# A directional convolution on one core: one halved matmul in the first tile, and the half taps of every seventh step given out singly

**Profile.** The page is one execution under the profiler, slowest core; times in us unless marked ns, Lnnn a source line. Parts: engine busy times, 40 slices in busy tenths (PEclk is TensorE's granted clock), DMA queues, the critical chain, the costliest instruction groups (busy, mean ns, idle before and its releaser), DMA issues.

```text
span 2234.2 us, 28732 instructions
## 1 busy us (share of the span) xinstructions
PE 2179.8 (98%) x10768; PEld 2019.8 (90%) x10768; DVE 2067.8 (93%) x2234; ACT 1841.2 (82%) x2762; POOL 1977.7 (89%) x857
## 2 busy tenths in 40 slices
PE   1999999999999999999999999999999999999998
PEld 1999999999999999999999999999999999999998
DVE  7999999999999999999999999999999999999896
ACT  5979888798887978889788787988879888897775
POOL 5889898899988988899998988989989998998985
PEclk9999999999999999999999999999999999999999
DMA  6245363443725337254362634536354372543424
GB/s 182 49 83 122 50 114 93 89 102 52 158 47 108 91 58 157 34 108 99 63 144 34 123 88 78 125 50 113 94 92 98 61 162 34 107 100 50 99 34 75
DMA packets 47083, 202.13 MB, mean 90 GB/s; under 512 B 3040, under 2 KB 7136, under 8 KB 45664
## 3 DMA queue, kind: packets, MB, share of 16 engines
q0 software_dynamic: 30192, 94.97, 26.1%
q1 hardware_dynamic: 16752, 105.34, 18.3%
HBM read 104.88 MB, written 146.80 MB: 113 GB/s over the span
## 4 chain that ended last, share of the span: by engine, by line
PE 88%; DVE 8%; ACT 2%; issue 1%; DMA 0%; POOL 0%; SPq 0%; DVEq 0%; ACTq 0%
PE psum L922 88%; DVE psum L775 3%; DVE products L702 2%; DVE psum L784 1%; DVE psum L702 1%; ACT psum L587 1%; ACT psum L555 1%; DVE acc L724 1%; ACT hid L569 0%; DMA acc<-x 0%; DVE acc L756 0%; POOL hlo L332 0%; DVE fields L807 0%; DVE part_sums L794 0%; DVE mean_b L678 0%
## 5 line engine op out<-in xcount | busy, mean ns | idle before, releaser
L587 ACT ACTIVATE psum<-psum,bias,rstd 128x448 f32<-128x448 f32 x1792 | 1201.7, 694 | 345.8 <-PE psum L922 341.7
L922 PE MATMUL psum<-hhi,w_hi 128*128 128x448 f32 (+1 forms) x3600 | 1308.6, 364 | 46.6 <-ACT hhi L574 45.3
L363 POOL TENSOR_TENSOR acc<-acc,products 128x896 f32<-128x896 f32 x333 | 1164.5, 3497 | 183.8 <-DVE products L702 173.5
L922 PE MATMUL psum<-hhi,w_lo 128*128 128x448 f32 x3584 | 1307.0, 365 | 0.0
L922 PE MATMUL psum<-hlo,w_hi 128*128 128x448 f32 x3584 | 1016.0, 365 | 0.3 <-POOL hlo L332 0.3
L784 DVE SCALAR_TENSOR_TENSOR psum<-xn,dw_f,psum 128x896 f32<-128x896 f32 x768 | 882.9, 1150 | 72.4 <-ACT psum L559 66.7
L922 PEld LDWEIGHTS psum<-hhi,w_hi 128*128 128x128 f32 x3600 | 676.3, 188 | 102.7 <-issue 45.3
L922 PEld LDWEIGHTS psum<-hlo,w_hi 128*128 128x128 f32 x3584 | 673.1, 188 | 52.4 <-POOL hlo L332 0.9
L922 PEld LDWEIGHTS psum<-hhi,w_lo 128*128 128x128 f32 x3584 | 673.4, 188 | 51.4
L702 DVE TENSOR_TENSOR products<-psum,fields 128x896 f32<-128x896 f32 x555 | 602.6, 1086 | 18.4 <-ACT psum L587 16.0
L332 POOL TENSOR_TENSOR hlo<-hid,hhi 128x896 fp32r<-128x896 f32 x112 | 264.4, 2361 | 12.9 <-ACT hhi L574 12.9
(11 more groups left out here) (67 smaller groups left out, 448.5 us busy)
## 6 DMA issues: line engine op xcount, KB each, us to landing
out<-acc POOLq DMA_DIRECT2D x96, 896.0 KB, 7.7
out<-x SPq DMA_DIRECT2D x16, 3136.0 KB, 12.5
xpad<-x SPq DMA_DIRECT2D x30, 1568.0 KB, 15.0
out<-acc POOLq DMA_DIRECT2D x15, 448.0 KB, 5.6
acc<-x SPq DMA_DIRECT2D x4, 784.0 KB, 6.7
xpad<-pw_t SPq DMA_DIRECT2D x1, 2048.0 KB, 12.2
out<-products SPq DMA_DIRECT2D x2, 224.0 KB, 1.9
dw_f<-dw SPq DMA_DIRECT2D x1, 9.0 KB, 8.2
```

Source lines behind the costliest of these rows:

```text
L363: nc.gpsimd.tensor_tensor(a, a, p, ALU.add).then_inc(added_s, 1)
L587: nc.scalar.activation(m, m, ACT.Identity, bias=bias[ip][:, g, d:d + 1], scale=rstd[ip][:, g:g + 1]).then_inc(biased_s, 1)
L922: last = nc.tensor.matmul(maps(n0 * UNITS + q)[:, side, x0:x1], w[:, kk, col:col + P], h_part(h, t, nl, kk)[:, x0:x1], start=s == 0, stop= ...
```

**Old kernel.**

| | before |
|---|---|
| time, median of 3 runs | 2235.83 us (2235.17 to 2236.3) |
| the profiled execution's own time | 2235.95 us |
| its span | 2234.2 us |
| busy: TensorE matmul / weight load | 2179.8 (98%) / 2019.8 (90%) us |
| busy: VectorE / ScalarE / GpSimd | 2067.8 (93%) / 1841.2 (82%) / 1977.7 (89%) us |
| granted TensorE clock, mean | 0.999 |
| matmuls | 10768 |
| chain that ended last | PE 88%, DVE 8%, ACT 2%, issue 1% |

**Task.**

```python
# x: 16 x 256 x 56 x 56 float32
xg = group_norm(x, groups=32)
h = depthwise_conv3x3(xg, dw_weight)          # padding 1
h = gelu(h)
maps = einsum('bchw,oc->bohw', h, pw_weight) + pw_bias   # 256 -> 8*256 channels
maps = maps.reshape(B, 8, C, H, W)
out = zeros_like(x)
for i, (dx, dy) in enumerate(OFFSETS8):
    out = out + maps[:, i] * (roll(xg, shift=(dy, dx), axis=(-2, -1)) - xg)
return x + out
```

**Modification.** The matmul that was given out in two pieces in tile 4 of each image, with a width that differed from image to image, is whole. One matmul, in the third unit of the very first tile, is given out in two halves of 224 columns. The taps of the seventh step are given out half by half: the order is the same, but three halves instead of four lie between the products of units 6 and 7, two follow unit 7, and the last half stands behind the first product of the next tile.

```diff
+            def half_tap(n0, b0, c, j, g):
+                conv, ky, kx = conv_of(n0, c), *divmod(TAPS_DVE[j], 3)
+                if j == 0:
+                    dve.wait_ge(start_s, upto(START_OF, b0, c) + (g + 1))
+                else:
+                    dve.wait_ge(tap_s, upto(TAPS_OF, b0, c) + (2 * (j - 1) + g + 1))
...
             def tap(n0, b0, c, j):
...
-                if s == SINGLE:
-                    for g in range(HALVES):
...
             def body(n0, b0, last):
                 nonlocal stats
+                held = ()
                 for nl in range(STEPS):
                     t, par = nl % TILES, nl // TILES
-                    taps = iter(range(NT) if not (last and nl + 3 >= STEPS) else ())
+                    single = (nl + 3) % CSTEPS == SINGLE
+                    taps = iter(range(NT) if not single and not (last and nl + 3 >= STEPS) else ())
+                    half_taps = iter(itertools.product(range(NT), range(HALVES)) if single else ())
+
+                    def half_tap_next():
+                        for j, g in itertools.islice(half_taps, 1):
+                            half_tap(n0, b0, nl + 3, j, g)
 
                     def tap_next():
                         for j in itertools.islice(taps, 1):
                             tap(n0, b0, nl + 3, j)
+                        half_tap_next()
+                        half_tap_next()
...
                     first_product(n0, nl, 0)
+                    for j, g in held:
+                        half_tap(n0, b0, nl + 2, j, g)
+                    held = ()
                     first_product(n0, nl, 1)
...
                     kept_product(n0, nl, 6)
                     tap_next()
-                    tap_next()
-                    kept_product(n0, nl, 7)
-                    tap_next()
+                    if single:
+                        half_tap_next()
+                        kept_product(n0, nl, 7)
+                        half_tap_next()
+                        half_tap_next()
+                        held = tuple(half_taps)
+                    else:
+                        tap_next()
+                        kept_product(n0, nl, 7)
+                        tap_next()
...
-            CUT_AT = (4, 3, 0, 2)
-            CUT_WIDTH = (64, 64, 128, 128, 192, 192, 224, 224, 256, 256, 320, 320, 384, 384, 32, 32)
+            HALVED_FIRST = (0, 2, 0, 2)
...
                         cuts = (0, PX)
-                        if (t, u, side, s) == CUT_AT:
-                            cuts = (0, CUT_WIDTH[(n0 + nl) // TILES], PX)
+                        if (n0 + nl, u, side, s) == HALVED_FIRST:
+                            cuts = (0, PX // 2, PX)
```

More of the change, by code:

```diff
@@ L760, in last_tile @@
                                                 ALU.add).then_inc(final_s, 1)
+            def half_tap(n0, b0, c, j, g):
[4 more added lines that the diff above has]
+                    dve.wait_ge(tap_s, upto(TAPS_OF, b0, c) + (2 * (j - 1) + g + 1))
+                d = conv[:, g, :].rearrange("p (r c) -> p r c", c=W)
+                nc.vector.scalar_tensor_tensor(
+                    d, xn[c % 2][:, g * TR + ky:g * TR + ky + ROWS, kx:kx + W],
+                    dw_f[:, g, TAPS_DVE[j]:TAPS_DVE[j] + 1], d, ALU.mult, ALU.add).then_inc(tap_s, 1)
             def tap(n0, b0, c, j):
```

**Outcome.** The kernel needs nearly the same time, 0.39% less.

| | before | after |
|---|---|---|
| time, median of 12 runs each | 2236.35 us (2233.93 to 2238.13) | 2226.81 us (2222.3 to 2232.98) |
| ratio, 95% interval | | 0.9961 [0.9951, 0.9971] |
| the profiled execution's own time / span | 2235.95 / 2234.2 us | 2229.87 / 2228.1 us |
| PE matmul busy | 2179.8 us | 2165.4 us |
| matmuls | 10768 | 10753 |

The kernel became 9.5 us faster, and its runs spread more: 10.7 us from the shortest to the longest, against 4.2 us before.

What follows compares the result with a forecast made beforehand. TensorE was taken to bound the kernel, ending the chain of waits for 88% of the span. All matmuls at 0.200 us without stalls gave 2208 us, the new 15 us stall 2223; forecast 2222 us, between 2206 and 2240.

Steps and rivals of the forecast that it cites:

- Two paces, and the cuts as what starts the slow one: TensorE's matmuls take 0.200 or about 0.207 us; slow stretches begin at tile 4's cut matmul and cost some 22 us.
- The old wait goes: Tile 4: TensorE's stall for the last product, 11 times, 5.3 us, should go; the product comes 0.59 us earlier.
- The held half makes a new wait of about 1 us in 15 images, 15 us: Held half delays GELU, next convolution, bias and add: stall about 0.9 us, 1.0 with restart, in 15 images, 15 us.
- Every matmul at 0.200 us, so 2223 us: TensorE's whole matmul stream at 0.200 us: 2208 us without stalls, 2223 us with the new stall, 12.5 us earlier.
- the unlikely branch: Remaining cut or a new stall throws TensorE into the slow pace for good, about 2278 us; slower given chance 0.14.
- the predicted sum: Whole kernel: matmuls at 0.200 us plus the new stall end 12.5 us earlier, 2223 us.
- Slow throughout at 2278 us as the way to the other side: TensorE at 0.207 us throughout after the remaining cut or a new stall, no later cut restoring it; slower, chance 0.14.
- its tail: The whole kernel's slower outcome, chance 0.14, with about 2278 us if TensorE runs at 0.207 us throughout.

**Why the prediction was right, but for one term.**

The main cause of the measured gain, 2236.35 to 2226.81 us (ratio 0.9961), is that TensorE spends less of the run in the slower of its two paces, 0.2067 instead of 0.200 us a matmul at the same granted clock. The matmuls that were cut in every image put it there; taking them away left 278 us of slow pace in the profiled execution against 696 us. That is 13.5 us of time (418 us, of which 3.2% are the slowness), and about 9 us of it were given back to longer waits: 13 of 0.99 us where 11 of 0.39 us had been. With about 1 us for the cuts themselves this comes near the 6.1 us between the two profiled executions (2235.95 and 2229.87 us). The one after was 3 us over its median; one image less at the slow pace, worth about 3.5 us, would explain the 9.5 us between the medians (an estimate, since the other executions left no trace). With the cuts put at another place of tile 4 in the changed kernel, the time was 2245.58 us.

- **Two paces, and the cuts as what starts the slow one.** The prediction said that TensorE has two paces, that the slow stretches begin at the cut matmul and that the pace is fast again after the wait ahead of it. For the cuts it was right: four of the five slow stretches before begin there, and with a cut of 64 columns put into the changed kernel behind the wait, the pace went from 0.200 to 0.207 us at that very matmul. A cut doesn't always do it. Of the eight widths (each used in two images), four left the fast pace fast, the 224 columns that the change keeps among them. For the wait it was right in 10 of 11 cases: before, the pace was slow behind the first one, from 130.43 us to the cut at 133.11 us, 13 matmuls, under 0.1 us.
- **The old wait goes.** The prediction said that TensorE's wait in tile 4 for the last product of the tile before would go: with three half taps ahead of the last product instead of four the product would be in time. Right: the 11 waits for that product, 5.3 us in the weight load's rows, are gone.
- **The held half makes a new wait of about 1 us in 15 images, 15 us.** The prediction let the one half tap that is held back to the next tile delay GELU, and with it the start of the next convolution, a bias and the add that frees TensorE's buffer. That chain was right: the matmul came 0.89 us late and lost 0.11 us more. With no half tap held back (three behind the last product), GELU started about 1.0 us earlier and these waits were gone. The number was 13 in the profiled execution, since at the slow pace TensorE needs the buffer later and hardly waits: 12.9 us plus two short waits.
- **Every matmul at 0.200 us, so 2223 us.** This is the step that failed. The prediction took the pace after each wait as fast and left the slow one to the unlikely branch. In fact a wait itself sometimes starts a slow stretch, and that is an ordinary part of a run: in the eight traces together, 7 of the 85 waits in tile 4 that met TensorE at the fast pace did. The trace of before had one of them, the short stretch at 130.43 us. The 278 us in the profiled execution are 9.0 us; the term was sized at zero. The shortest of the 12 runs, 2222.3 us, lies at the predicted sum, and the median of 2226.81 us about one image at the slow pace above it (134 us of fast work take 4.5 us longer at the slow pace and save the wait's 1 us, so about 3.5 us, an estimate). A trace near that time bears it out: without the halved matmul the profiled execution took 2226.04 us and had one image at the slow pace.
- **Slow throughout at 2278 us as the way to the other side.** The prediction feared that TensorE would fall into the slow pace and stay there. In 12 runs that didn't happen to this kernel. It did happen to its neighbours: with no half held, three of four runs took 2271.76 to 2277.26 us and one 2211.21 us; with the cuts alone changed, ten runs lay between 2212.96 and 2272.43 us. The traces say why: what protects the changed kernel is the very wait that costs it 13 us. At the slow pace a short one of 0.2 us remains in each image, and it gives TensorE a chance to come back, as at 1905 us; of eight such short waits in the traces of the kernels that have this wait, five ended the slow pace. With no half held, or with the cuts alone changed, the long slow stretch of the trace has no such wait in it and lasts to the end. The prediction gave its tail the right size but didn't see what keeps the kernel from it.

What the two halves of the change are worth follows. The new order of the half taps alone, with all the old cuts, took 2234.51 us, a ratio of 1.0 [0.9981, 1.0019] to the kernel before. The change of the cuts alone gave a median of 2227.53 us, about that of both together, but over a spread of 59 us instead of 11. And with no half tap held back and one matmul of 224 and 224 columns in each image, the kernel took 2211.62 us, 2210.67 to 2212.53 in four runs on another chip: without the long wait, and with something regular that ends a slow pace.

What sets the pace is not settled. It isn't the granted clock, which is 1.00 in both. The runs show only that it holds over hundreds of matmuls and changes at an interruption of the even stream, a wait or a matmul of another width.

**What to carry to other kernels.**

Where one engine is busy for 98% of the span, count its instructions in equal stretches and compare the spacing: a busy share hides two paces 3% apart, which here were worth up to 60 us. When a wait is removed, follow each instruction that was moved to the last thing that waits for it (here a half tap, GELU, a bias and an add further on), and ask also what the wait did for the engine. Judge a kernel with two paces by the spread of many runs, since one run may show either.

**What the runs showed of the hardware.**

- A stream of matmuls of 128 by 128 against 448 columns in this 4-byte type, each with its own weight load, runs at 0.200 or 0.2067 us each at a granted clock of 1.00. Either pace lasted up to the end of a run (with no half held from 266 us on). The Trainium skill, TensorE: Matmul & The Clock Gate, Back-to-back issue gap, gives N ÷ 2.4 + 2.5 ns as the isolated gap of a single matmul on a warm engine, by which 448 columns would take 189 ns, an estimate; both paces measured here are longer, and the measurement decides.
- A wait that makes a matmul only 0.06 us late can switch the pace to the slow one (266.01 us with no half tap held back), and one of 0.2 us of the weight load, which puts the matmuls back by 0.10 us, can switch it back (1904.90 us in the changed kernel).
- A cut in two pieces costs little by itself, 0.01 to 0.1 us: before, the matmul behind pieces of 64 and 384 columns started 0.29 us after the start of the pair, behind 192 and 256 columns 0.23 us and behind 224 and 224 columns 0.21 to 0.22 us, against 0.20 or 0.207 us for a whole one. The slow pace that follows it can cost 4.5 us an image.
